# Where weight loads are issued and awaited, how the result is stored, and over which slots hosted work is spread in a four-layer block

## The edit

Weight stages keep their list of loads (`hold`) instead of starting it; `issue` and `landed` are called by SyncE in blocks of other stages. The loads of layer 0's feed-forward part go to the start of the kernel. The constants `later`, `slot`, `within` and `first` of the routing move from the start into the weights of layer 2's experts. The result is stored in four DMAs, each behind its addition. Both attentions spread the hosted steps over all their slots, the lead-in among them.

```diff
@@ class Arrivals
+        # self.rest is without later, slot, within, first
-        for (tile, source), loaded in zip(weights.pairs, weights.loaded):
-            sp.dma_start(tile, source).then_inc(loaded, 16)
+        for w in weights:
+            w.issue(sp)
...
-    def clear(self):
-        with self.nc.Block() as block:
-            @block.sync
-            def _(sp):
-                sp.wait_ge(self.filled, self.n_filled)
+    def landed(self, sp):
+        sp.wait_ge(self.filled, self.n_filled)
@@ class Gains
+    def share(self, n, slots):
+        return range(n * self.steps() // slots, (n + 1) * self.steps() // slots)
@@ apply_condition
-def apply_condition(nc, m, name, i, tok=False):
+def apply_condition(nc, m, name, i, tok=False, issue=(), landed=(), fetched=None):
+            @block.sync
+            def _(sp):
+                for weights in issue:
+                    weights.issue(sp)
+                for weights in landed:
+                    weights.landed(sp)
...
+                if fetched is not None:
+                    dve.wait_ge(fetched, 16)
@@ class Weights
-    def start(self, *pairs):
+    def hold(self, *pairs):
+        self.pairs = pairs
         self.loaded = [self.sem(f"loaded{i}") for i in range(len(pairs))]
-        with self.nc.Block() as block:
-            @block.sync
-            def _(sp):
-                for (tile, src), loaded in zip(pairs, self.loaded):
-                    sp.dma_start(tile, src).then_inc(loaded, 16)
-    def arrive(self):
-        with self.nc.Block() as block:
-            @block.sync
-            def _(sp):
-                for loaded in self.loaded:
-                    sp.wait_ge(loaded, 16)
+    def issue(self, sp):
+        for (tile, source), loaded in zip(self.pairs, self.loaded):
+            sp.dma_start(tile, source).then_inc(loaded, 16)
+    def landed(self, sp):
+        for loaded in self.loaded:
+            sp.wait_ge(loaded, 16)
@@ attention_small_heads (ScalarE, and VectorE alike)
+                if landed is not None:
+                    landed.landed(sp)
...
-                    if beside is not None and step >= 0:
-                        for n in range(step * beside.steps() // SLOTS, (step + 1) * beside.steps() // SLOTS):
+                    if beside is not None:
+                        for n in beside.share(step - steps.start, len(steps)):
                             beside.scalar(act, n)
@@ add_product
+            @block.sync
+            def _(sp):
+                if out is not None:
+                    for n, (o, t) in enumerate(quarters):
+                        sp.wait_ge(s_added, n + 1)
+                        sp.dma_start(out[:, o, t], m.xT[:, o, t]).then_inc(s_stored, 16)
+                    sp.wait_ge(s_stored, 16 * len(quarters))
...
-                            dve.tensor_tensor(m.xT[:, o, t], m.xT[:, o, t], scaled[:, h], ALU.add)
+                            dve.tensor_tensor(m.xT[:, o, t], m.xT[:, o, t], scaled[:, h], ALU.add).then_inc(s_added, 1)
@@ attention_wide_heads (VectorE, and ScalarE alike)
-                for slot in range(-1, SLOTS):
+                for n in range(G):
+                    read(jobs_of(-1)[0][3 * n:3 * n + 3])
+                    for step in beside.share(n, G + SLOTS):
+                        beside.vector(dve, step)
+                for slot in range(SLOTS):
...
-                    if beside is not None and slot >= 0:
-                        for step in range(slot * beside.steps() // SLOTS, (slot + 1) * beside.steps() // SLOTS):
-                            beside.vector(dve, step)
+                    for step in beside.share(G + slot, G + SLOTS):
+                        beside.vector(dve, step)
@@ attention_over_batch
                 sp.dma_start(sin[:, :, :], d["l2_sin"]).then_inc(loaded, 16)
+                sp.dma_start(m.gain[:, 0], m.last_gain).then_inc(back, 16)
@@ the layers
-            with weights_l0(nc, d) as w, Arrivals(nc, m, d, gains.kT) as arrivals:
-                gains.prepare(0, 2, arrivals, w)
-                arrivals.arrive(w)
-                layer0(nc, m, d, w, gains)
-                arrivals.clear()
-            with WideWeights(nc, d, "l1a") as w:
-                with weights_l0f(nc, d) as w_ffn:
-                    w.start(*w.pairs)
-                    layer0_ffn(nc, m, w_ffn)
-                layer1(nc, m, d, w, gains)
+            with weights_l0f(nc, d) as w_ffn:
+                with weights_l0(nc, d) as w, Arrivals(nc, m, d, gains.kT) as arrivals:
+                    gains.prepare(0, 2, arrivals, (w, w_ffn))
+                    arrivals.arrive((w, w_ffn))
+                    layer0(nc, m, d, w, gains, arrivals)
+                with WideWeights(nc, d, "l1a") as w:
+                    layer0_ffn(nc, m, w_ffn, w)
+                    layer1(nc, m, d, w, gains)
...
-                layer1_ffn(nc, m, d, w1)
-            w.arrive()
-            w_ffn.arrive()
+                layer1_ffn(nc, m, d, w1, (w1, w_ffn, w))
...
-        apply_condition(nc, m, "l0_cond2", 1)
-        w.arrive()
+        apply_condition(nc, m, "l0_cond2", 1, issue=(w_next,))
...
-    apply_condition(nc, m, "l1_cond2", 3, tok=True)
-    w.arrive()
+    apply_condition(nc, m, "l1_cond2", 3, tok=True, issue=issue, landed=issue[0:2])
...
-        apply_condition(nc, m, "l2_cond", 0)
-        # a block that fetches the last gain
+        apply_condition(nc, m, "l2_cond", 0, landed=landed)
...
-        apply_condition(nc, m, "l2_cond2", 1, tok=True)
+        apply_condition(nc, m, "l2_cond2", 1, tok=True, issue=(w3a, w3))
...
-        # a block that waits for the last gain, ahead of layer 3
-        apply_condition(nc, m, "l3_cond2", 0, tok=True)
+        apply_condition(nc, m, "l3_cond2", 0, tok=True, fetched=back)
...
-        # a block of its own that stores the result in one DMA
-        add_product(nc, m, "l3_down", w.t_d, hq, mean=mean[:, 2:3])
+        add_product(nc, m, "l3_down", w.t_d, hq, mean=mean[:, 2:3], out=out)
```

More of the change, by code:

```diff
@@ L108, in __init__ @@
         self.rest = [(m.xT, "xT"), (m.ident, "ident"), (m.ident_b, "ident_b"), (m.mask_causal, "mask_causal"),
-                     (m.mask_window, "mask_window"), (m.mask_turned, "mask_turned"), (m.later, "later"), (m.slot, "slot"),
-                     (m.within, "within"), (m.first, "first"), (m.rank, "rank8")]
+                     (m.mask_window, "mask_window"), (m.mask_turned, "mask_turned"), (m.rank, "rank8")]
         self.zeros = self.sb("zeros", [P, 1024])
@@ L134, in _ @@
                 sp.wait_ge(self.late, self.n_late)
-                for loaded in weights.loaded:
-                    sp.wait_ge(loaded, 16)
-    def clear(self):
-        with self.nc.Block() as block:
-            @block.sync
-            def _(sp):
-                sp.wait_ge(self.filled, self.n_filled)
+                for w in weights:
+                    w.landed(sp)
+    def landed(self, sp):
+        sp.wait_ge(self.filled, self.n_filled)
 class Gains(Stage):
@@ L808, in _, with add_product @@
                     read_jobs(dve, "dve", step, 1, normalise)
-                    if beside is not None and step >= 0:
-                        for n in range(step * beside.steps() // SLOTS, (step + 1) * beside.steps() // SLOTS):
+                    if beside is not None:
+                        for n in beside.share(step - steps.start, len(steps)):
                             beside.vector(dve, n)
-def add_product(nc, m, name, w, x, bias=None, mean=None):
+def add_product(nc, m, name, w, x, bias=None, mean=None, out=None):
     kts = w.shape[1]
@@ L819, in add_product @@
         acc = st.ps("acc", [P, CT, NT])
-        s_sum, own_dve = st.sem("sum"), st.sem("own_dve")
+        s_sum, own_dve, s_added, s_stored = (st.sem(n) for n in ("sum", "own_dve", "added", "stored"))
         scaled = st.sb("scaled", [P, 2, HALF])
+        quarters = [(o, slice(h * HALF, (h + 1) * HALF)) for o in range(CT) for h in range(NT // HALF)]
         with nc.Block() as block:
+            @block.sync
[5 more added lines that the diff above has]
+                    sp.wait_ge(s_stored, 16 * len(quarters))
             @block.tensor
@@ L952, with attention_wide_heads @@
 L1_ITEMS = 2 * L1_GROUP
-def attention_wide_heads(nc, m, d, name, weights, beside=None):
+def attention_wide_heads(nc, m, d, name, weights, beside):
     scale = 128 ** -0.5
@@ L1095, in keep_v @@
                             act.activation(v[:, u % 2, n, :], prj[:, at[job] % 3, :], ACT.Copy).then_inc(s_vkept, 1)
-                for slot in range(-1, SLOTS):
+                for n in range(G):
+                    keep_v(jobs_of(-1)[0][3 * n:3 * n + 3])
+                    for step in beside.share(n, G + SLOTS):
+                        beside.scalar(act, step)
+                for slot in range(SLOTS):
                     early, late = jobs_of(slot)
@@ L2030, in layers123 @@
             layer2_ffn(nc, m, d, w_ffn, w, w3)
[L2031 to L2034, removed]
             if stop >= 7:
```

(46 more changed lines are left out.)

26 lines of the change are left out of this document (8 added, 18 removed).

## The program it belongs to

```python
# base = sigmoid(r) * num / max(den, 1e-8), out = base * (0.8 + 0.2 * tf)
# num and den come from scans over the tokens, forward and backward, of k, v
x = x + L0_attn(L0_cond(x, fside, fside, ...))    # 16 heads of 16, causal, ternary weights
x = x + L0_ffn(L0_cond2(x, fside, fside, ...))    # low-rank experts with an argmax gate
x = x + L1_attn(L1_cond(...))                     # 16 heads of 128, window, rotary
x = x + L1_ffn(L1_cond2(...))                     # 64 routed experts and a shared one
x = x + L2_attn(L2_cond(...))                     # 32 heads of 8 over the batch
x = x + L2_ffn(L2_cond2(...))                     # 64 routed experts, top 8
x = x + L3_attn(L3_cond(...))                     # 16 heads of 16, not causal
x = x + L3_ffn(L3_cond2(...))                     # ternary weights, SwiGLU, RMS norm
```

## The kernel as it stood

| what | value |
| --- | --- |
| median of 3 runs (lowest to highest) | 1583.0 us (1580.49 to 1585.79) |
| profiled execution: its own time, its span | 1572.53 us, 1571.2 us |
| mean granted TensorE clock | 0.848 |
| TensorE matmul, VectorE, ScalarE, GpSimd busy | 67%, 62%, 36%, 22% of the span |
| stretch 783 to 790 us, compute engines busy | 0.00 us (13 loads are issued) |
| DMA, mean | 82 GB/s |

### One profiled run, no edit

One profiled execution on the slowest core, in us unless ns is written; L12 is line 12 of the kernel. 1 busy time (PEld: TensorE's weight loads), 2 busy tenths in 40 slices (PEclk: granted clock), 3 DMA queues, 4 the chain that ended last, 5 costly groups with the idle time before them and its releaser, 6 DMA issues. The chain is left out here.

```text
span 1571.2 us, 17417 instructions
## 1 busy us (share of the span) xinstructions
PE 1045.5 (67%) x5542; PEld 665.0 (42%) x5546; DVE 975.2 (62%) x1980; ACT 568.1 (36%) x1337; POOL 350.4 (22%) x288
## 2 busy tenths in 40 slices
PE   0176675398798888987566767026176875599855
PEld 0144343233455455544343554013165554466433
DVE  7659997226888999888546224746844332244366
ACT  5225654102555456556441430111022220145453
POOL 0000000003222322221003750620177772000031
PEclk9968875589999999999778988666598997799988
DMA  9300000300100100000053972025076774200000
GB/s 375 128 2 2 2 2 1 135 0 8 40 2 14 41 1 14 1 0 1 31 205 106 340 252 93 1 74 188 26 234 206 236 230 171 78 3 3 1 0 28
DMA packets 46781, 128.55 MB, mean 82 GB/s; under 512 B 8419, under 2 KB 14267, under 8 KB 44483
## 3 DMA queue, kind: packets, MB, share of 16 engines
q1 hardware_dynamic: 35939, 95.96, 17.5%
q0 software_dynamic: 10752, 31.47, 6.3%
HBM read 94.77 MB, written 32.90 MB: 81 GB/s over the span
## 5 line engine op out<-in xcount | busy, mean ns | idle before, releaser
L1311 POOL DMA_INDIRECT l_moe_got<-routed_rows,l_moe_get x96 | 99.5, 1037 | 247.3 <-DVE l_moe_get L1572 218.7
L1137 POOL TENSOR_TENSOR l_attn_k<-tok 128x512 f32<-128x512 f32 x32 | 51.6, 1612 | 376.8 <-DVE tok L1164 376.8
L1586 DVE CAST l_moe_put<-l_moe_got 64x1 uint32<-64x1 f32 (+1 forms) x128 | 19.3, 151 | 156.2 <-ACT l_moe_half L1480 98.6
L1377 PE MATMUL l_moe_banks<-l_moe_xsT,l_moe_wt 128*88 128x128 f32 (+1 forms) x768 | 110.2, 291 | 0.0
L1320 POOL DMA_INDIRECT routed_out<-l_moe_y,l_moe_put x96 | 96.4, 1004 | 39.0 <-issue 23.8
L1473 ACT ACTIVATE l_moe_xsT<-l_moe_banks 128x256 f32<-128x256 f32 x96 | 36.7, 382 | 175.4 <-PE l_moe_banks L1366 175.2
L1377 PEld LDWEIGHTS l_moe_banks<-l_moe_xsT,l_moe_wt 128*88 128x88 f32 (+1 forms) x768 | 99.7, 183 | 0.5 <-issue 0.4
L1104 ACT ACTIVATE l_attn_probs<-l_attn_banks,l_attn_bias 128x128 f32<-128x128 f32 (+1 forms) x128 | 52.8, 420 | 125.4 <-DVE l_attn_bias L1175 125.2
L1366 PE MATMUL l_moe_banks<-ident,l_moe_got 128*128 128x128 f32 x192 | 44.4, 316 | 68.5 <-DMA l_moe_got<-routed_rows,l_moe_get 65.9
L304 DVE TENSOR_TENSOR_SCAN gains_f<-gains_dec,gains_f 128x256 f32<-128x256 f32 x128 | 89.2, 756 | 0.3
L1164 DVE TENSOR_TENSOR tok<-l_attn_banks,l_attn_sin 64x512 f32<-64x512 f32 x128 | 88.1, 688 | 1.7
(11 more groups left out here) (335 smaller groups left out, 2653.0 us busy)
## 6 DMA issues: line engine op xcount, KB each, us to landing
l_moe_wt<-in_l_w_e SPq DMA_DIRECT2D x64, 304.0 KB, 3.7
l_moe_wt<-in_l_w_e SPq DMA_DIRECT2D x32, 512.0 KB, 5.1
routed_out<-arrivals_zeros SPq DMA_DIRECT2D x28, 512.0 KB, 14.8
l_moe_wt<-routed_out SPq DMA_DIRECT2D x8, 1024.0 KB, 4.9
l_moe_wt<-routed_out SPq DMA_DIRECT2D x8, 768.0 KB, 6.2
l1a_w_q<-in_l_w_q SPq DMA_DIRECT2D x4, 512.0 KB, 5.7
l1a_w_k<-in_l_w_k SPq DMA_DIRECT2D x4, 512.0 KB, 7.0
l1a_w_v<-in_l_w_v SPq DMA_DIRECT2D x4, 512.0 KB, 7.5
```

What stands on the lines that cost most here:

```text
L1137: pool.tensor_tensor(qk["qk".index(kind)][:, u % 2, h, :], straight[:, n % 2, :], crossed[:, n % 2, :], ALU.add).then_inc(s_pos, 1)
L1311: pool.indirect_dma_start(got[:, u % RING, :], None, routed.rows, bass.IndirectOffsetOnAxis(ap=get[:, u:u + 1], axis=0)).then_inc(gathered ...
L1377: last = pe.matmul(banks[0:rows_i, 2 + u % 2, n * P:(n + 1) * P], wt[:, u % ring, at:at + rows_i], xsT[:, u % 2, ct, :], start=ct == 0, st ...
```

## Forecast, written ahead of the run

The prediction took pauses where only SyncE issues loads, and VectorE in layer 0's small-head attention, as bounds. 21 - 1.5 + 3 + 3 + 13 = 38.5 us took 1583 to about 1544 us, range 1530 to 1557.

## Measured

Change in run time: -2.4%.

The changed kernel takes 1546.6 us (median of 4 runs, 1545.3 to 1547.1) where the kernel before takes 1584.4 us: 37.8 us less, a ratio of 0.976 with a 95% interval from 0.974 to 0.979. The forecast was 1544 us, in a range from 1530 to 1557.

The account below looks back on a forecast made before the run.

Parts of the forecast that it names:

- the forecast's terms for them: Issues, awaits and store: 21 us from pauses less 1.5 for landing, 3 from small blocks, 3 from the store; 25.5 us.
- The pauses: Three stretches where only SyncE issues loads, 24 us: 21 us gained beside conditioning, less 1.5 us for landing at layer 1's experts.
- the step that priced a block at 0.47 us: Seven small blocks go; one block's last issue and the next's first lie some 0.47 us apart: about 3 us gained.
- The store: Storing the 1 MB result by quarters leaves only a quarter behind the last addition: 3 us gained.
- the step failed that moved a piece into the lead-in for nothing: Layer 0's attention: 16 of 98 hosted steps move into the lead-in, where VectorE waits for TensorE: 13 us gained.
- the step that counted nothing: Layer 1's wide attention: only 6 of 128 steps move into a lead-in where TensorE never idles; nothing counted.
- The way to a slower kernel: Hosted scans hold up both lead-ins, TensorE's clock stays low and it sets the attentions' pace: 1594 us; slower, chance 0.02.

## Afterwards

### Why the prediction was right in its sum, and wrong in some of its steps

**The main cause.** The kernel is 37.8 us faster above all because SyncE's loads are issued beside a conditioning stage instead of in blocks in which no engine computes. With the loads of three of these blocks put back, and all else of the change kept, the kernel took 1566.2 us instead of 1546.6 us: 19.6 us of the 37.8, or 16.7 us by the traces, stage by stage. With only the hosting put back it took 1560.2 us, so issues, awaits and store together bring 23.3 us (interval 18 to 30) over the kernel before; the forecast's terms for them add up to 25.5 us. The rest of the gain comes from hosting steps in the lead-ins of the two attentions (the steps ahead of their slot 0), some 6 us each when it was changed alone.

**The pauses: right in kind, and within 3 us.** The forecast took 21 us for three pauses and gave back 1.5 us for loads that have to land. With the three blocks put back, the stretches around them are 6.7, 6.3 and 7.0 us longer, together 20.0 us, but the routing behind two of them is 1.9 and 1.5 us shorter. So 3.4 us are given back, not 1.5. The forecast foresaw that issuing and landing hold up the conditioning ahead of layer 1's experts; it did not foresee what that does behind it. The router, 32 matmuls of TensorE, took 5.19 to 6.18 us in all 8 cases with a pause ahead of the conditioning, and 7.06 us in 7 of 8 without one, at a granted clock of 0.50. At layer 1 this is so because the router now starts 4 us behind the transposes instead of 2, when the stretch at the upper clock is over; at layer 2 because the clock doesn't rise behind the transposes. Another thing the forecast left out: the first conditioning's own work was done at 277.7 us, but its block ended only with SyncE's eight issues, at 279.7 us.

**The small blocks: the step that priced a block at 0.47 us missed.** That was the distance between the issues of two blocks one behind the other, with nothing to wait for. It is near the 0.7 us of the two blocks that awaited four loads behind a conditioning. But two blocks that await 13 loads, long landed, cost 4.2 us when they were put back, 2.1 us each, and the block ahead of layer 3 cost 3.1 us. The two stretches that lost four of the seven blocks, and no pause, are 4.6 and 3.1 us shorter, where the forecast had some 3 us for all seven.

**The store: right in kind, the size too large.** Behind the last addition 7.5 us became 5.8 us, 1.7 us gained where 3 were forecast: a last quarter still has to be issued and to land. The whole kernel's time does not resolve it.

**Layer 0's attention: the step failed that moved a piece into the lead-in for nothing and took all of its VectorE time off the rest, 13 us.** The work did move: VectorE was busy for 21.5 us of the lead-in instead of 9.4, and 12.8 us less behind it. But the lead-in grew by 2.2 us, since scans stand ahead of reads for which TensorE waits, and behind it only 8.8 us of time fell away. With this part alone the kernel was 6.3 us faster (interval 3 to 10), and its attention took 173.4 us, where three executions that host from slot 0 took 179.6 to 182.4 us. What every trace shows is the tail behind the last maximum, where VectorE has little but hosted steps left: 35.2 to 36.6 us with the old hosting, 29.4 to 31.5 us with the new, 5.1 us less in the mean. Ahead of it the two kinds overlap, from 143.0 to 147.1 and from 136.6 to 147.1 us. There the clock may play a part: the attentions with the old hosting had a mean granted clock of 0.71 to 0.73, those with the new one 0.73 to 0.79, and at 0.73 both kinds are only 1.7 us apart (179.6 and 177.9 us). Whether the hosting raises the clock or these executions merely had more of it was not tried.

**Layer 1's attention: the step that counted nothing missed.** With this part alone the kernel was 6.2 us faster (interval 3 to 10); in the traces the attention shrinks by 3.2 us. The forecast rightly saw that the scans may hold up this lead-in, and it did grow, by 5.0 us; but the slots, which have six steps fewer, took 8 us less.

**The way to a slower kernel** that the forecast named, in which the hosted scans thin TensorE's feed in the lead-ins and its clock stays low, came about only in its first half, and no working stood behind its 1594 us. The lead-ins grew, but in layer 0's the granted clock was 0.58 where it had been 0.59, and behind it 0.78 where it had been 0.75.

**In sum** the forecast's 38.5 us met 37.8 us because errors cancelled. Layer 0's attention was taken for some 5 us too much, the pauses with what they give back for 3 and the store for 1; layer 1's attention was taken for 3 us too little, and the small blocks for at least 5. That the sum fell so close owes something to luck.

### What to carry to other kernels

A stage in which one engine only issues DMAs was worth most of its length when it moved beside compute (20 us of 24 here, less 3.4 us lost in the stages behind), and it is read directly from the windows in which no engine is busy; check that the issues and the landings do not outlast the host stage, whose block ends with them. Hosted work that moves into a lead-in is not free just because the engine idles there on average: in order, it stands ahead of what another engine waits for, and in layer 0's attention the gain that every trace shows lay in the tail. Read a stage's gain from several executions of each kind, since a single pair of profiles was off by 12 us here.

### What the runs showed of the hardware

Removing an idle pause cost clock behind it, in two ways. Each router of 32 matmuls follows 16 transposes of 3.3 to 3.7 us. With a pause of some 7 us ahead of the conditioning the granted clock stood at 0.93 (2.4 GHz for most of the stretch) in the first 2.4 us of layer 2's router; without it at 0.50 (1.2 GHz), and the same matmuls took 7.06 instead of 5.19 us. There, the traces differ in how long the clock had been down when the transposes began. In the kernel before it fell at 1051.5 us, 10 us ahead of them, and stood at 1.00 from 1065.3 us, right behind them. In the changed kernel it fell at 1024.0 us, 1.3 us ahead of them, and stood at 0.50 up to 1041 us, though TensorE was busy without a gap for the router's 7.06 us. All eight executions fit: 0.9 to 1.3 us in the three with 7.06 us, 3.6 us or more in the five others, among them the one that took 5.45 us without a pause. At layer 1's router the clock rose behind the transposes in all eight; the router had the upper clock when it began 1.4 to 2.0 us behind them, and had none of it when it began 4.0 to 5.1 us behind. Layer 0's gates, which have no transposes ahead, ran at 0.50 with the pause and without it, 6.97 us each. The Trainium skill, page "TensorE: Matmul & The Clock Gate", section "What's actually happening", says that the array runs at the lower clock when idle and that the clock follows how busy it has been. That agrees with the rise behind the transposes; by that alone the clock should also have risen in the 7.06 us of layer 2's router, and these rows show that it did not. Why a fall just ahead of the transposes keeps it down was not found.

Scans of VectorE and an addition of GpSimd slow each other: two scans take 2.30 us beside the addition and 1.24 us alone, the addition 1.70 us instead of 1.26 us. The Trainium skill, page "SBUF — State Buffer", section "SBUF: two separate sides", says that the two engines share one pair of ports, which a VectorE operation with two SBUF inputs and a GpSimd operation that reads SBUF can only hold one at a time. The direction agrees with the traces. One by one, the first scan runs from 370.76 us for 0.69 us and the second from 371.36 us for 1.69 us; the second ends 0.5 us behind the addition (370.81 to 372.51 us), about what a scan takes alone.

A block in which SyncE awaits loads that have long landed cost 2.1 us between layer 1's experts and layer 2, 3.1 us ahead of layer 3, where it waited for a single transfer, and 0.7 us behind two of the conditionings: more than the half microsecond between the issues of two blocks one behind the other, and not one price.
